# TensorE's order in an attention pair-step: the value product directly behind the score products, inverse rows and transposes after it

### Which function is being tuned?

```python
x = x + 0.5 * ffn(layernorm(x), ...)
x = x + attn(layernorm(x), Wq, Wk, Wv, Wo)
x = x + 0.5 * ffn(layernorm(x), ...)

def attn(x, Wq, Wk, Wv, Wo):               # B, T, C = 8, 256, 128
    q, k, v = heads(x @ Wq), heads(x @ Wk), heads(x @ Wv)   # 16, 4, 4 heads of 64
    k, v = repeat(k, 4), repeat(v, 4)
    q, k = rope(q), rope(k)
    att = softmax(where(causal, q @ k.T / sqrt(64), -inf))
    y = att @ v
    return merge_heads(y) @ Wo
```

### What was edited?

In TensorE's pair-step, the value product of pair p-2 (`pv`) and then `inverse_rows` of the same pair now come directly behind the score products; the first transposes and the query projection follow. The wait for the previous pair's scaling (`s_y`) moves from `inverse_rows` to `pv`, as `pv` is now the first that writes bank 6. ScalarE's `copy_inverse` waits for `inverse_rows` (`s_rtr`) instead of for `pv`. Nothing else is changed.

```diff
--- before.py
+++ after.py
@@ -686,7 +686,6 @@
             def inverse_rows(b, p):
 
                 wait(pe, s_wide, b * PAIR + (p + 1))
-                wait(pe, s_y, b * PAIR + p)
                 for j in range(TPB):
                     last = nc.tensor.transpose(bank[6][:, T + j * P:T + (j + 1) * P],
                                                inv_wide[:, p % 2, j, :, :].rearrange("p k d -> p (k d)"), ident)
@@ -695,6 +694,7 @@
             def pv(b, p, slot):
 
                 wait(pe, s_pt, b * H + (2 * p + 2))
+                wait(pe, s_y, b * PAIR + p)
                 q = p % PAIR
                 for kt in range(TPB):
                     for k in range(2):
@@ -724,14 +724,14 @@
                 def attention_step(b, p, slot, first=False, last=False, tail=False):
                     if not tail:
                         qk(b, p, slot, first)
+                    if (p >= 2 or not first) and (p < 2 or not tail):
+                        pv(b, p - 2, slot if p >= 2 else 1 - slot)
+                        inverse_rows(b, p - 2)
                     if (p >= 1 or not first) and (p < 1 or not tail):
                         p_transposes(b, 2 * p - 2)
                     if not tail and p in Q_STEP and not (last and p > 3):
                         nb, g = Q_STEP[p]
                         q_proj(b + nb, g, use(b, f"q{g}", last))
-                    if (p >= 2 or not first) and (p < 2 or not tail):
-                        inverse_rows(b, p - 2)
-                        pv(b, p - 2, slot if p >= 2 else 1 - slot)
                     if not tail and not last:
                         if p in (1, 2):
                             kv_proj(b + 1, p - 1, use(b, f"kv{p - 1}"))
@@ -894,7 +894,7 @@
 
                 def copy_inverse(b, p):
 
-                    wait(act, s_pv, b * PAIR + (p + 1))
+                    wait(act, s_rtr, b * PAIR + (p + 1))
                     wait(act, s_y, b * PAIR + (p - 1))
                     nc.scalar.copy(inv_rows[:, p % 2, :], bank[6][:, T:2 * T]).then_inc(s_rb, 1)
```

### Where does the old version spend its time?

One profiled execution on the slowest core, in us unless ns is written; L12 is line 12 of the kernel. 1 busy time (PEld: TensorE's weight loads), 2 busy tenths in 40 slices (PEclk: granted clock), 3 DMA queues, 4 the chain that ended last, 5 costly groups with the idle time before them and its releaser, 6 DMA issues.

```text
span 517.4 us, 11801 instructions
## 1 busy us (share of the span) xinstructions
PE 424.9 (82%) x3536; PEld 298.2 (58%) x3536; DVE 334.1 (65%) x1452; ACT 316.6 (61%) x1015; POOL 190.5 (37%) x250
## 2 busy tenths in 40 slices
PE   0946789956899999997999997999999774668994
PEld 0824567623467676665676664766666452456772
DVE  4788578837465565655665746566667479757883
ACT  1456354422478788786687776887888744654441
POOL 2003775004163543632533525436323100277700
PEclk9985699975599999999999999999999997558999
DMA  8951322000110101011111010110111011222202
GB/s 272 407 164 45 82 80 63 3 1 21 31 32 22 43 22 42 22 43 25 35 26 41 21 43 22 25 37 23 39 38 27 2 50 31 57 75 76 75 9 84
DMA packets 24079, 29.17 MB, mean 56 GB/s; under 512 B 7888, under 2 KB 18256, under 8 KB 23760
## 3 DMA queue, kind: packets, MB, share of 16 engines
q1 hardware_dynamic: 20800, 21.41, 14.4%
q0 software_dynamic: 3072, 6.30, 4.5%
q10 hardware_dynamic: 144, 0.76, 0.4%
HBM read 15.87 MB, written 4.19 MB: 39 GB/s over the span
## 4 chain that ended last, share of the span: by engine, by line
PE 62%; DVE 15%; ACT 7%; issue 7%; DMA 3%; POOL 3%; DVEq 1%; SPq 0%; ACTq 0%; POOLq 0%
PE bank L704 9%; PE bank L682 8%; PE bank L673 6%; PE bank L655 5%; PE bank L670 5%; PE bank L590 5%; PE bank L716 5%; PE bank L640 4%; PE bank L691 4%; POOL bufB L360 3%; DVE bufB L1262 3%; PE bank L574 2%; DMA bufB<-gather_table,token_u 2%; PE bank L548 2%; PE bank L535 2%
## 5 line engine op out<-in xcount | busy, mean ns | idle before, releaser
L360 POOL DMA_INDIRECT bufB<-gather_table,token_u x64 | 64.0, 1000 | 94.1 <-DVE token_u L1075 75.5
L893 ACT COPY bufB<-bank 128x384 f32<-128x384 f32 x128 | 61.2, 478 | 48.7 <-PE bank L682 41.1
L1262 DVE TENSOR_TENSOR bufB<-bank,bufB 128x256 f32<-128x256 f32 x64 | 27.2, 425 | 91.3 <-PE bank L673 84.0
L394 POOL TENSOR_TENSOR inv_wide<-rinv,const 128x256 f32<-128x256 f32 x64 | 52.0, 812 | 89.6 <-DVE rinv L1253 89.6
L682 PE MATMUL bank<-const,bufC 128*128 128x128 f32 x384 | 69.1, 289 | 0.3 <-ACT bufC L886 0.3
L886 ACT ACTIVATE bufC<-bufB,nmax 128x256 f32<-128x256 f32 x128 | 63.8, 498 | 0.0
L682 PEld LDWEIGHTS bank<-const,bufC 128*128 128x128 f32 x384 | 42.0, 142 | 35.9 <-issue 28.5
L884 ACT ACTIVATE bufC<-bufB,nmax 128x128 f32<-128x128 f32 x128 | 52.1, 407 | 15.3 <-DVE nmax L1272 14.5
L385 POOL TENSOR_TENSOR bufA<-bufA,const 128x512 f32<-128x512 f32 x32 | 36.1, 1127 | 58.7 <-DMA bufA<-bufA 58.7
L1272 DVE CUSTOM_DVE_ANT_0 bufB<-bank,const 128x256 f32<-128x256 f32 x128 | 53.7, 419 | 0.0
L1269 DVE CUSTOM_DVE_ANT_0 bufB<-bank,const 128x128 f32<-128x128 f32 x128 | 35.3, 276 | 10.6 <-issue 5.5
(11 more groups left out here) (146 smaller groups left out, 893.7 us busy)
## 6 DMA issues: line engine op xcount, KB each, us to landing
bufA<-bufA SPq DMA_DIRECT2D x128, 64.0 KB, 2.0
w_gu<-gate_up_dram SPq DMA_DIRECT2D x1, 4096.0 KB, 12.7
w_down<-down_dram SPq DMA_DIRECT2D x1, 2048.0 KB, 17.0
gather_table<-xn SPq DMA_DIRECT2D x2, 1024.0 KB, 10.6
x<-x_dram SPq DMA_DIRECT2D x4, 256.0 KB, 6.3
gather_table<-wdense SPq DMA_DIRECT2D x2, 512.0 KB, 4.1
bufB<-gather_table,token_u POOLq DMA_INDIRECT x64
const<-shape_constants_dram ACTq DMA_DIRECT2D x1, 747.0 KB, 5.0
```

The costliest lines, as they stand in the source:

```text
L360: nc.gpsimd.indirect_dma_start(out=rows[:, j, :], out_offset=None, in_=table, in_offset=bass.IndirectOffsetOnAxis(ap=token_u[:, j:j + 1], ...
L893: nc.scalar.copy(pT[:, h % 4, :], bank[4 + h % 2][:, 0:3 * P]).then_inc(s_pt, 1)
```

### How long did it take before?

| | |
|---|---|
| time, median of 3 runs | 519.52 us (519.32 to 522.71) |
| the profiled execution | 519.51 us, span 517.4 us |
| TensorE matmul busy (PE) | 424.9 us, 82% |
| VectorE (DVE) | 334.1 us, 65% |
| ScalarE (ACT) | 316.6 us, 61% |
| GpSimd (POOL) | 190.5 us, 37% |
| chain that ended last, by engine | PE 62%; DVE 15%; ACT 7%; issue 7%; DMA 3%; POOL 3% |

### What did the forecast say?

TensorE sets attention's pace, so its waits count: 519.5 us before, plus 15 in even steps and 20 in odd ones for the uncovered gap, plus 6 for a loop through ScalarE, makes 560 us; 8 times in 10 between 547 and 572.

### Faster or slower?

Slower: a run takes 9.2% more time than it did.

The changed kernel takes 569.05 us (median of 4 runs, 566.27 to 569.4) against 519.72 us before: ratio 1.092, 95% interval 1.087 to 1.098. That is 49.3 us more; 41 were forecast. No instruction came or went (11801 in both).

What follows compares the result with a forecast made beforehand.

Steps and rivals of the forecast that it cites:

- the loop through ScalarE: Attention: later first transposes delay ScalarE's in-order copies, including the inverse rows the next scaling needs; 0.1 us per step, 6 us.
- the gap behind the scores: Attention, TensorE: the 0.68 us wait for VectorE's scaling after the scores, now uncovered in every step; 35 us.
- the prediction's prices: Attention: gap 0.68 us, filled before by first transposes (0.48) and, in odd steps, a query projection (0.87); loop 0.1 per step.
- The way to the other side: Attention: inputs always ready, scaling early enough to free TensorE of its 9.5 us wait; about 510 us, chance of faster 0.03.

### Why was the prediction right in direction and range, and where its sum was off?

The forecast was 560 us (547 to 572) and the kernel took 569.05 us. The direction and the range held; the excess, 41 us forecast and 49.3 measured, was too small by a sixth. From the first to the last scaling attention took 51.1 us longer. Taking the loop through ScalarE out first, that divides into about 32 us for the gap behind the scores, 13 for the loop and 6 for stretches at half clock. The forecast had 35, 6 and nothing.

- **The main cause, shown.** In the changed order TensorE's first work behind the scores overwrites the y that VectorE's scaling has yet to read, and the scaling is always late. Two paths of about the same length make it late: VectorE's program has it wait for the scores of the same step, and it needs the inverse rows that ScalarE copies late in its step, behind the first head's exponentials. TensorE waits for it 62 times, 58.5 us, against 10.3 us in the kernel before. With both paths cut and the changed order kept, the wait fell to 3 times, 4.5 us, and the kernel took 510.78 us (one run). Copying the inverse rows first on ScalarE gave 17.9 us alone, freeing the scaling of its wait for the scores gave 14.2 alone, and both gave 58.3: each path takes over where the other is cut.

- **The gap behind the scores: right as a wait, and in sum by luck.** The prediction said that scores, scaling and 0.14 us more make a gap of 0.68 us, that transposes and query projection had filled it, and that it would now lie bare in every step, for 35 us. With the inverse rows copied first on ScalarE, which leaves little but this gap, a step showed 0.69 us, and the kernel took 551.13 us, 31.7 over the kernel before. At full clock a sequence of eight steps lost 4.3 us there (38.46 for 34.17), where the prediction's prices give 4.6. The steps did not lose what it said, though. Even steps, which have no query projection, lost 0.16 to 0.21 us and not 0.48: the first transposes moved behind the inverse rows, where they take 0.33 us of the chain and not 0.48, and the value product ahead of the inverse rows saves another 0.13. Three odd steps lost 0.63 to 0.73, as priced, but the one with both a query and a key/value projection lost 1.55 (5.41 to 6.96). The two errors nearly cancel.

- **The loop through ScalarE: seen, but mis-sized.** This term of the sum failed. The prediction named the loop (first transposes later, ScalarE's copies in order behind them, the copy of the inverse rows last) and priced it at 0.1 us per step, 6 us, without a row that shows its length. In 51 of 64 steps it, not the scores, held the scaling last. Copying the inverse rows first, which cuts it, gave 17.9 us. At full clock the loop costs 39.7 - 38.46 = 1.24 us per sequence, 0.16 us per step and some 8 us in the first seven sequences. Another 4.4 us lay in the last one (32.95 to 28.53 us): from its fifth step on TensorE has no projections left there and most steps took 3.15 to 3.78 us before; the loop holds four of them at 4.26. About 4 us of the 17.9 were one stretch at half clock that was gone with it in that one run, and 1 us lies ahead of the scalings.

- **TensorE's clock: not foreseen.** Behind the pause at each turn of the hardware loop TensorE now stands a second time, 1.99 us, and the granted clock is 0.53 over the next 11 us; before, it stayed at 1.00. Two such turns cost about 3 us more each: 45.35 and 45.51 us for sequences that take 39.7 elsewhere, where the turn itself had cost 2.4 to 2.7 us before. The Trainium skill (page "TensorE: Matmul & The Clock Gate", section "What's actually happening") says that a hardware monitor sets the clock gate by how busy TensorE has lately been; the trace agrees, with the fall during the second of the two pauses. It does not follow each time: with the inverse rows copied first, the second pause was 1.33 us at one turn and 1.36 at the other, and only behind the first did the clock fall. So that the second pause brings it is argued from the traces and was not tried.

- **Which move cost what.** Swapping value product and inverse rows alone: 515.04 us, 4.4 less than before, of which the traces credit 2.8 to attention. With the query projection also behind them: 534.9 us, 20 more. By the prediction's prices, with the first transposes (0.48 us) still in the gap of 0.68, this would have cost 0.2 us in each of 30 odd steps, 6 us. It cost 2.0 us per sequence (1.0 in the step with both projections, 0.3 to 0.4 in the other odd ones), some 14 us, and about 5 more at the two turns, where the clock halved. With the first transposes behind them as well, the whole change: 569.05 us, 34 more. Here the prices give 0.48 us in 62 steps, 30 us, and 6 for the loop. Moving the transposes did double harm: it took the last cover from the gap, and it started ScalarE later (its copy held the scaling 51 times instead of 5).

- **The way to the other side.** The prediction's strongest way to a faster end was a scaling early enough to free TensorE, at about 510 us. It was not this kernel, since nothing in it moves the scaling. With both paths to the scaling cut the kernel came to 510.78 us. That the mechanism works is shown; that the figure fits is partly luck, as that kernel also has the gain of the swapped order, and TensorE waits 5.5 us for GpSimd's spread inverse sums, which it hardly did before.

What stays open: the 26 us that only both cuts together gave back can't be divided between the paths. Nor was the kernel before run with both cuts, so how much of the 58.3 us (569.05 to 510.78) would be gained in the old order too is not known.

### What carries over to other kernels?

Before moving an instruction forward, look at what the first instruction of the moved block waits for, and at what had been running in that wait: cover that is moved behind a wait is lost in every step. Then follow the moved output round to the wait's own condition; if it feeds an engine whose program delivers that condition late in its step, the move closes a loop, whose length is the sum of all its links. Where two such paths are about equally long, cutting one shows only part of the cost (17.9 and 14.2 us here, 58.3 for both), so test them together as well, and in the old order too.

### What was unexpected?

The order within a pair of small TensorE blocks changes the time a little: with the value product ahead of the inverse rows, the key transposes (L647) follow other transposes instead of the value product, and their link in the chain is 0.22 instead of 0.37 us. The chain in an even step, first with only value product (L704) and inverse rows (L690, before L691) swapped, then in the kernel before (start us, duration us):

```profile
254.23 0.87 PE bank L704 x8
255.10 0.37 PE bank L690 x2
255.47 0.22 PE bank L647 x2
```

```profile
258.60 0.80 PE bank L704 x8
259.40 0.37 PE bank L647 x2
259.77 0.33 PE bank L682 x3
```

The three links from the first of the block to L647 come to 0.87 + 0.37 + 0.22 = 1.46 us; before, inverse rows (0.41, just ahead of the lines shown), value product and L647 came to 1.58. That 0.12 us is nearly all that an even step gained (3.93 to 3.80 us). Why a link is shorter behind transposes, no run here shows.
